# Attention in a fused AdaLN/MoE kernel: the row maxima as rows 96 and 97 of the shifted scores' operands, parted by VectorE behind the turn, with turn and projection in the products' PSUM banks

## The diff under test

The two parts of the maxima become two further contraction rows (96 and 97) of the second score product: the keys `kp` hold ones there, and the masked queries `qm` hold the turned maxima, so the selector product, `selr` and the mask are gone. TensorE turns the 16 raw maxima of a sequence into a free quarter of a `psO` bank, VectorE makes the rounded part and the rest from there, and two DMAs on the SyncE queue carry the 16 rows of each to one row of `qm`; the product waits for their landing. The turn stands at the start of a lap, the parting too; the projection writes to the last quarter of the `psO` bank, and several waits for `psM` and `psW` fall away, while `mix` now waits for `keep` of two sequences before. Query and key loads are issued apart, and two fills of expert regions move from SyncE's queue to ScalarE's.

```diff
--- before.py
+++ after.py
@@ -44,8 +44,7 @@
 C_ID = 0
 C_TRI = C_ID + P
 C_ONESB = C_TRI + P
-C_SEL = C_ONESB + P
-C_MASK = C_SEL + 4
+C_MASK = C_ONESB + P
 C_EXP = C_MASK + 4
 C_REG = C_EXP + E + 1
 C_TILE = C_REG + E + 1
@@ -69,7 +68,6 @@
     col = np.arange(32)
     for j in range(4):
         c[:, C_ONESB + 32 * j:C_ONESB + 32 * j + 32] = (col // 8 == j)[None, :]
-        c[:, C_SEL + j] = (p < 32) & (p % 8 // 2 == j)
         c[:, C_MASK + j] = (p % 32) // 8 == j
     c[:, C_EXP:C_EXP + E + 1] = np.arange(E + 1)
     c[:, C_REG:C_REG + E + 1] = np.arange(E + 1) * REGION
@@ -1119,12 +1117,15 @@
 
 
 PAIR_BUFFERS = 3
+MAX_ROW = 96
 PAIR_LOADS = 16 * 6
 
 
-def load_pair(m, sp, n, b):
-
-    for side, parts in ((m.qp[b], (0, 1, 0)), (m.kp[b], (2, 2, 3))):
+def load_pair(m, sp, n, b, sides="qk"):
+
+    for name, side, parts in (("q", m.qp[b], (0, 1, 0)), ("k", m.kp[b], (2, 2, 3))):
+        if name not in sides:
+            continue
         for r, a in enumerate(parts):
             sp.dma_start(side[32 * r:32 * r + 32].bitcast(F32),
                          m.qk_dram[a, :, bass.ds(n * PAIR, PAIR)].rearrange("(g r) t -> r g t", g=HG)
@@ -1229,7 +1230,7 @@
                 for b in range(2):
                     nc.gpsimd.memset(aT[b][:], 0.0).then_inc(cleared, 1)
                 for b in range(2):
-                    nc.gpsimd.memset(m.qm[b][:].bitcast(F32), 0.0).then_inc(m.zeroed, 1)
+                    nc.gpsimd.memset(m.qm[b][0:MAX_ROW].bitcast(F32), 0.0).then_inc(m.zeroed, 1)
                 pool.wait_ge(cleared, 2)
                 pool.wait_ge(m.zeroed, 2)
                 for n, b, i in unrolled(GROUPS, 2):
@@ -1575,11 +1576,12 @@
 
 def attention_loads(m, ctx):
 
-    m.qp, m.kp = ([m.sb(f"{x}{b}", [96, HG, PAIR], F32R, ctx) for b in range(PAIR_BUFFERS)]
-                  for x in ("qp", "kp"))
+    m.qp = [m.sb(f"qp{b}", [96, HG, PAIR], F32R, ctx) for b in range(PAIR_BUFFERS)]
+    m.kp = [m.sb(f"kp{b}", [MAX_ROW + 2, HG, PAIR], F32R, ctx) for b in range(PAIR_BUFFERS)]
     m.pair_in = m.sems(*(f"a_pair{b}" for b in range(PAIR_BUFFERS)))
-    m.qm = [m.sb(f"qm{b}", [96, HG, 4, PAIR], F32R, ctx) for b in range(2)]
+    m.qm = [m.sb(f"qm{b}", [MAX_ROW + 2, HG, 4, PAIR], F32R, ctx) for b in range(2)]
     m.qm_in = m.sems("a_qm_in0", "a_qm_in1")
+    m.max_in = m.sems("a_max_in0", "a_max_in1")
     m.qk_out = m.sems("p_qk_out0", "p_qk_out1")
     m.zeroed = m.sem("a_zeroed")
 
@@ -1594,11 +1596,31 @@
             sp.dma_start(m.qm[k % 2][rows, :, j, :].bitcast(F32), source).then_inc(m.qm_in[k % 2], 16)
 
 
+def send_max(m, sp, s, rows, ready, shifted):
+
+
+    to, half = m.qm[(s // 2) % 2], slice((s % 2) * P, (s % 2 + 1) * P)
+    if s >= 4:
+        sp.wait_ge(shifted, HG * (s - 3))
+    for w in range(2):
+        sp.wait_ge(ready, 2 * s + w + 1)
+        sp.dma_start(to[MAX_ROW + w:MAX_ROW + w + 1, :, :, half].rearrange("o g j k -> o (g j) k").bitcast(F32),
+                     rows[:, w, :].bitcast(F32)).then_inc(m.max_in[s % 2], 16)
+
+
+def max_landed(engine, m, s):
+
+    engine.wait_ge(m.max_in[s % 2], 32 * (s // 2 + 1))
+
+
 def stores_landed(m, engine):
 
 
     for b in range(2):
         engine.wait_ge(m.qk_out[b], 16 * GROUPS // 2)
+
+
+MAXIMA, BY_WO = slice(2 * P, 3 * P), slice(3 * P, 4 * P)
 
 
 def attention(m, d):
@@ -1608,23 +1630,22 @@
     with ExitStack() as ctx:
         sb = lambda n, s, dt=F32: m.sb(n, s, dt, ctx)
         two = lambda n, s, dt=F32: [m.sb(f"{n}{b}", s, dt, ctx) for b in range(2)]
-        selr = sb("selr", [P, HG, P], F32R)
         qp, kp, pair_in = m.qp, m.kp, m.pair_in
         qm, qm_in = m.qm, m.qm_in
         km = two("km", [96, HG, 4, P], F32R)
         vb = two("vb", [P, HEADS, 32])
         mneg = two("mneg", [P, HG, 4])
-        xm = two("xmx", [P, 4, HG, 2])
-        mxT = two("mxT", [P, 4, P], F32R)
+        mxT = two("mxT", [HEADS, 2, P], F32R)
         prob = [m.arena[:, b * HG * 4 * P:(b + 1) * HG * 4 * P].rearrange("p (g k) -> p g k", g=HG) for b in range(2)]
         rec = two("rec", [P, P])
         oT = two("oT", [P, P])
         ps1, ps2 = m.ps("ps1", [P, 2, 512], ctx), m.ps("ps2", [P, 2, 512], ctx)
         psM, psW = m.ps("psM", [P, 512], ctx), m.ps("psW", [P, 512], ctx)
         psO = m.ps("psAO", [P, 2, 512], ctx)
-        (cleared, made, km_pool, km_act, vb_done, scored, maxed, link, parted, turned, mxT_done, shifted,
+        cleared = m.zeroed
+        (made, km_pool, km_act, vb_done, scored, maxed, turned, mxT_done, shifted,
          exped, mixed, divided, projected, kept) = m.sems(
-            "a_cleared", "a_made", "a_km_pool", "a_km_act", "a_vb", "a_scored", "a_maxed", "a_link", "a_parted",
+            "a_made", "a_km_pool", "a_km_act", "a_vb", "a_scored", "a_maxed",
             "a_turned", "a_mxT", "a_shifted", "a_exped", "a_mixed", "a_divided", "a_projected", "a_kept")
         post = Post(m, ctx, psW, psM)
         tiles = TileTable(m, ctx, "1", post.router.indexed)
@@ -1642,19 +1663,26 @@
         with nc.Block(no_gpsimd_drain=True) as block:
             @block.sync
             def _(sp):
-                for k in range(PAIRS):
-                    ahead = k + 1
-                    if 2 <= ahead < PAIRS:
-                        if ahead >= PAIR_BUFFERS:
-                            sp.wait_ge(shifted, HG * 2 * (ahead - PAIR_BUFFERS + 1))
-                        if ahead % 2 == 0:
-                            sp.wait_ge(m.qk_out[ahead // 2 % 2], 16 * (ahead // 4 + 1))
-                        load_pair(m, sp, ahead, ahead % PAIR_BUFFERS)
+                sp.wait_ge(m.qk_out[1], 16)
+                load_pair(m, sp, 2, 2)
+                send_max(m, sp, 0, mxT[0], mxT_done, shifted)
+                for k in range(1, PAIRS):
+                    send_max(m, sp, 2 * k - 1, mxT[1], mxT_done, shifted)
+                    if PAIR_BUFFERS <= k + 1 < PAIRS:
+                        sp.wait_ge(shifted, HG * 2 * (k + 2 - PAIR_BUFFERS))
+                        load_pair(m, sp, k + 1, (k + 1) % PAIR_BUFFERS, "k")
                     if k >= 2:
                         sp.wait_ge(shifted, HG * 2 * (k - 1))
-                        load_masked(m, sp, k)
-                    if k in (2, 3):
-                        fill_region(m, sp, EARLY_FILLS + k - 2)
+                        load_masked(m, sp, k, range(3))
+                    send_max(m, sp, 2 * k, mxT[0], mxT_done, shifted)
+                    if k >= 2:
+                        load_masked(m, sp, k, (3,))
+                    if k + 2 < PAIRS:
+                        sp.wait_ge(scored, HG * 2 * (k + 3 - PAIR_BUFFERS))
+                        if k % 2 == 0:
+                            sp.wait_ge(m.qk_out[(k + 2) // 2 % 2], 16 * ((k + 2) // 4 + 1))
+                        load_pair(m, sp, k + 2, (k + 2) % PAIR_BUFFERS, "q")
+                send_max(m, sp, SEQS - 1, mxT[1], mxT_done, shifted)
                 sp.wait_ge(mixed, SEQS)
                 lead_weights(m, sp, tiles, d["W1b"], m.late_w)
                 lead_rows(m, sp, tiles, 16 * (FILLS * E + 1),
@@ -1667,19 +1695,9 @@
                     pool.wait_ge(pair_in[k % PAIR_BUFFERS], PAIR_LOADS * (k // PAIR_BUFFERS + 1))
                     wait(pool, scored, HG * (s - 1))
                     for j in range(KM_POOL):
-                        ins = nc.gpsimd.tensor_scalar(km[s % 2][:, :, j, :], kp[side(s)][:, :, tok(s)].bitcast(F32),
+                        ins = nc.gpsimd.tensor_scalar(km[s % 2][:, :, j, :], kp[side(s)][0:96, :, tok(s)].bitcast(F32),
                                                       mask(j), None, ALU.mult)
                     ins.then_inc(km_pool, 1)
-
-                def part_max(s):
-                    p = s % 2
-                    pool.wait_ge(maxed, HG * (s + 1))
-                    wait(pool, turned, s - 1)
-                    hi, lo = (xm[p][:, :, :, w] for w in range(2))
-                    mine = mneg[p][:].rearrange("p g j -> p j g")
-                    nc.gpsimd.tensor_copy(hi.bitcast(F32R), mine).then_inc(link, 1)
-                    pool.wait_ge(link, s + 1)
-                    nc.gpsimd.tensor_tensor(lo, mine, hi, ALU.subtract).then_inc(parted, 1)
 
                 def spread_v(s):
                     p = s % 2
@@ -1693,10 +1711,6 @@
                 mask_k(0)
                 mask_k(1)
                 for b in range(2):
-                    ins = nc.gpsimd.memset(mxT[b][:].rearrange("p j k -> p (j k)").bitcast(F32), 0.0)
-                ins.then_inc(cleared, 1)
-                part_max(0)
-                for b in range(2):
                     nc.gpsimd.memset(vb[b][:], 0.0)
                 nc.gpsimd.memset(post.minus_half[:], -0.5).then_inc(cleared, 1)
                 mask_k(2)
@@ -1704,8 +1718,6 @@
                 for s in range(LAPS):
                     if s == 10:
                         pool.wait_ge(m.filled, 16 * (FILLS * E + 1))
-                    if s + 1 < SEQS:
-                        part_max(s + 1)
                     if s + 3 < SEQS:
```

(78 more changed lines are left out.)

## What the kernel has to compute

```python
def attention_part(x, ...):                       # x: (32, 128, 128)
    h = _layernorm(x, ln1_g, ln1_b)
    q, k, v = jnp.split(h @ w_qkv + b_qkv, 3, axis=-1)
    q = q.reshape(B, S, 16, 8); k = k.reshape(B, S, 16, 8); v = v.reshape(B, S, 16, 8)
    scores = jnp.einsum('bqhd,bkhd->bhqk', q, k) / np.sqrt(8)
    attn = jax.nn.softmax(scores, axis=-1)
    o = jnp.einsum('bhqk,bkhd->bqhd', attn, v).reshape(B, S, D)
    x = x + o @ w_o + b_o
    ...   # layernorm, router (top 2 of 8), the experts' rows
```

## Where the time went without the edit

| what | value |
|---|---|
| median time | 768.41 us (767.07 to 774.24, 3 runs) |
| profiled execution | 769.3 us, span 767.4 us |
| PE busy in the span | 621.0 us (81%) |
| PEld, DVE, ACT, POOL busy | 486.8, 471.6, 385.1, 431.7 us |
| granted clock, mean | 0.931 |
| first and last `score` product | 352.9 us, 551.9 us |

### Profiler output for the unedited kernel

One profiled execution on the slowest core, in us unless ns is written; L12 is line 12 of the kernel. 1 busy time (PEld: TensorE's weight loads), 2 busy tenths in 40 slices (PEclk: granted clock), 3 DMA queues, 4 the chain that ended last, 5 costly groups with the idle time before them and its releaser, 6 DMA issues.

```text
span 767.4 us, 17755 instructions
## 1 busy us (share of the span) xinstructions
PE 621.0 (81%) x5559; PEld 486.8 (63%) x5559; DVE 471.6 (61%) x1514; ACT 385.1 (50%) x841; POOL 431.7 (56%) x573
## 2 busy tenths in 40 slices
PE   5788867977878738877999999999972499999885
PEld 2545445876777626644666666666641499998882
DVE  3535343664555555766687788678645387886574
ACT  4333221444444416776667777777532255664442
POOL 2755652355555567545445777877657256664453
PEclk9899996899999966997999999999995599999999
DMA  7999814655556560855493435343101798888747
GB/s 235 237 264 322 247 36 123 177 161 155 150 161 169 164 238 9 256 202 164 149 249 98 124 84 133 96 133 94 43 29 39 220 289 238 252 244 245 204 161 240
DMA packets 106298, 131.23 MB, mean 171 GB/s; under 512 B 16272, under 2 KB 83888, under 8 KB 106096
## 3 DMA queue, kind: packets, MB, share of 16 engines
q1 hardware_dynamic: 92864, 109.40, 50.8%
q0 software_dynamic: 9088, 18.76, 7.2%
q10 hardware_dynamic: 4272, 2.14, 1.0%
HBM read 80.75 MB, written 49.50 MB: 170 GB/s over the span
## 4 chain that ended last, share of the span: by engine, by line
PE 24%; issue 13%; DVE 6%; POOL 4%; another core or an unknown queue 3%; DMA 2%; SPq 1%; ACT 1%; ACTq 0%; DVEq 0%; POOLq 0%
PE psO L2058 5%; PE psA L939 5%; PE ps L1884 3%; PE psAO L1914 2%; PE ps L1894 2%; PE ps L1896 2%; PE psAO L1923 2%; POOL late_rows L358 1%; DVE fh L2094 1%; DVE fo L2081 1%; DMA kp<-qk_parts 1%; DVE mneg L1735 1%; POOL km L1670 1%; PE psT L889 1%
## 5 line engine op out<-in xcount | busy, mean ns | idle before, releaser
L948 POOL DMA_INDIRECT expert_rows<-fo,to x78 | 80.8, 1036 | 77.6 <-DVE fo L2081 51.3
L948 POOL DMA_INDIRECT expert_rows<-eo,to x78 | 76.5, 981 | 79.4 <-ACT eo L1094 58.9
L1735 DVE TENSOR_REDUCE mneg<-ps 128x4 f32<-128x512 f32 x128 | 86.4, 676 | 49.6 <-PE ps L1884 40.7
L1833 ACT ACTIVATE arena<-ps 128x512 f32<-128x512 f32 x128 | 75.3, 589 | 58.8 <-PE ps L1896 58.1
L358 POOL DMA_INDIRECT dispatch_rows<-row,index x64 | 62.8, 981 | 53.7 <-DVE index L339 35.3
L939 PE MATMUL psA<-xh,wh 128*128 128x256 f32 (+1 forms) x234 | 73.8, 315 | 14.2 <-DVE xl L925 14.1
L921 DVE CAST xh<-psT 128x256 fp32r<-128x256 f32 x78 | 32.8, 421 | 75.2 <-PE psT L889 33.4
L358 POOL DMA_INDIRECT late_rows<-row,index x64 | 64.0, 1000 | 20.3 <-issue 15.1
L1826 ACT ACTIVATE km<-kp,const 96x512 fp32r<-96x512 f32 x96 | 67.8, 713 | 4.6 <-DMA kp<-qk_parts 2.5
L1884 PE MATMUL ps<-km,qp 96*128 96x512 f32 x128 | 63.2, 498 | 6.4 <-ACT km L1826 3.8
L939 PE MATMUL psA<-xh,wl 128*128 128x256 f32 (+1 forms) x234 | 67.2, 287 | 0.0
(11 more groups left out here) (232 smaller groups left out, 1596.5 us busy)
## 6 DMA issues: line engine op xcount, KB each, us to landing
late_rows<-tail SPq DMA_DIRECT2D x17, 1040.0 KB
wb<-in_W1b SPq DMA_DIRECT2D x29, 578.0 KB
w<-in_W SPq DMA_DIRECT2D x29, 304.0 KB
qk_parts<-qk SPq DMA_DIRECT2D x8, 1024.0 KB, 4.7
qp<-qk_parts SPq DMA_DIRECT2D x48, 128.0 KB
kp<-qk_parts SPq DMA_DIRECT2D x48, 128.0 KB
qm<-qk_parts SPq DMA_DIRECT2D x192, 32.0 KB
arena<-in_W1b SPq DMA_DIRECT2D x10, 578.0 KB
```

The costliest lines, as they stand in the source:

```text
L948: pool.indirect_dma_start(out=m.ybuf, out_offset=bass.IndirectOffsetOnAxis(ap=to[b][:, a:a + 1], axis=0), in_=out[b][:, a, :], in_offset=N ...
L1735: nc.vector.tensor_reduce(mneg[s % 2][:, g, :], ps1[:, g % 2, :].rearrange("p (j k) -> p j k", j=4), AX_X, ALU.max, negate=True).then_inc( ...
L1833: nc.scalar.activation(prob[s % 2][:, g, :], ps2[:, g % 2, :], ACT.Exp, scale=ATT_SCALE).then_inc(exped, 1)
```

## Forecast, written ahead of the run

The prediction took TensorE to bound the attention laps: 1.05 us less a lap over 32 laps gives 34 us, the start pays about 3 back, so 768.4 - 34 + 3 = 737 us, 80% range 726 to 751.

## On the chip

| | median | runs |
|---|---|---|
| kernel before | 770.92 us | 10 |
| kernel changed | 789.98 us (780.38 to 797.18) | 10 |

What follows compares the result with a forecast made beforehand.

Steps and rivals of the forecast that it cites:

- TensorE sets the pace, so four products of 0.24 us a lap are 0.96 us: Attention laps: TensorE, busy 75.7 of 80 us, sets the pace; removing four selector products saves 0.96 us a lap.
- The margin kept for other engines: Attention laps: not all of 1.2 us comes back, as three engines stand close together; laps 1.05 us shorter, 5.45 to 5.55.
- GpSimd's parting leaves the path: TensorE's turn of the maxima no longer waits for GpSimd's parting behind its scatters, worth 0.2 to 0.3 us in the mean.
- VectorE's relief: On VectorE in each lap, the spreading of 0.67 us gives way to two small operations, together some 0.35 us.
- The start pays 3 us back: Start of the attention: first maxima travel behind a pair's loads and fills compete with them, costing about 3 us.
- The way to the slower side: SyncE's queue: twelve loads make maxima 4.1 us late in 16 pairs, losing 66 us, about 800 us; slower chance 0.04.

## Afterwards

### Why the prediction was wrong

The prediction said 737 us, 726 to 751, and faster with a chance of 0.92. The kernel took 789.98 us, 2.1% more than before (1.0168 to 1.026).

**The main cause is the 64 small transfers that carry the maxima to rows 96 and 97.** They stand in SyncE's queue between the loads of keys and queries, and the queue stops at each until VectorE has made the maxima. The changed kernel with the transfers and the waits for them left out, and the exponential scaled to a thousandth so that the values stay finite, took 767.92 us (ratio to the kernel before 0.9952), 22 us less than with them. It is not that the maxima come late: in the whole attention the shifted products waited 1.0 us for them. What comes late is the load behind them. The twelve loads of masked queries of pair 2 (sequences 4 and 5) began 9.7 us ahead of their first use before, and 6.7 us ahead after; they met two fills of 2 MB each, nine issues took 7.54 us, three more had to wait for the next maxima and left 3.6 us after TensorE was ready, and TensorE stood for 11.6 us. That lap took 19.94 us instead of 5.53. With the transfers left out the loads began 10.4 us ahead, and that lap took 5.39 us with the DMA engines just as full (a share of 1.04 in both).

The long lap took both, fills and transfers. With the fills moved to an earlier stage the changed kernel took 774.68 us, 15.3 us less; but the kernel before with its fills moved to ScalarE's queue took 771.85 us, as without that (ratio 1.0012, 0.9975 to 1.0048), and the changed kernel without transfers stood the same fills in laps of 5.4 us. No run issued the transfers from another queue, so the share of their place in SyncE's queue and that of their own traffic and landing are told apart by the trace alone. The Trainium skill, "DMA: Bandwidth & Descriptors", section "Anatomy of one DMA — SWDGE (gpsimd) path", says that the DMA engines do not wait on semaphores and that any such wait happens on the issuing sequencer; it says so on the path of GpSimd's queue. If it is so for SyncE's queue too, a waiting transfer holds back all that its sequencer would issue next, and the trace agrees: the masked loads began 3.0 us closer to their first use than before (6.7 us against 9.7).

**"TensorE sets the pace, so four products of 0.24 us a lap are 0.96 us" failed.** The kernel before with these 128 products left out took 767.06 us, ratio 0.9965: 3 us, where the prediction counted 31 us for them and 34 for all. In laps without the routing's work four products were worth 0.47 us (5.53 to 5.06), and where that work begins they were worth 2.3 us in one cycle of four laps (26.46 to 24.18). In the twenty laps behind it, where normalisation and routing ride along in full, they were worth 0.25 us in all: four laps took 26.39 us before, and 26.21 and 26.74 without the products, while TensorE's busy time fell from 25.0 to 23.5 and 22.8 us. A busy share of 95% was read as a bound. The Trainium skill, "Perfetto Trace Analysis", section "Identifying the Most-Contended Engine", warns that matmul busy time is not a good measure of how close a kernel is to its roofline, because TensorE's instructions are pipelined. The trace agrees that they are: a product shown as 0.39 us starts 0.24 us behind the one ahead.

**The margin kept for other engines, "laps of 5.45 to 5.55 us", was mis-sized.** It came from busy sums of 4.7 to 5.1 us a lap. But engines in order wait for each other inside a lap: in two cycles of the kernel before, TensorE's turn stood 2.5 us for GpSimd's parting, and 3.5 us once the products were gone. The best that the change reached in those laps, without its transfers, was 25.45 us for four laps, 6.36 each, and 188.0 us from first to last turn of the maxima against 199.8: 11.7 us of the 34.

**That GpSimd's parting leaves the path was right in direction.** In the kernel before, the turn waited for it 1.2 to 1.3 us in one lap of four, 6.2 us in all. Without the transfers that lap took 6.33 us instead of 7.01; with the products alone left out it took 7.6. VectorE's relief was smaller than estimated: its two operations take 0.28 us each, 0.56 us for the 0.67 us of the spreading, not 0.35.

**"The start pays 3 us back" was the right place with the wrong size.** The fills were named there as competing with the maxima; together with the transfers they cost about 15 us, and through the loads, not the maxima.

**The way to the slower side** was seen in the same queue, but the wrong way round: twelve loads ahead of the maxima, 4.1 us late in each pair, 800 us. In the changed kernel the maxima held up the loads, not the loads the maxima. That its 800 us lie near the measured 790 is luck.

What stays open: which wait holds the laps with routing at 6.4 to 6.7 us. Taking 0.65 us a lap off GpSimd in the kernel before gave a ratio of 0.9974 (0.994 to 1.0008); moving the projection behind the row sums, where TensorE no longer waits early for VectorE's division, gave 4 us by medians, not clear of the noise, and only turned that wait (13.3 us) into one for the maxima (8.5 us). Taking both TensorE's products and GpSimd's spreading away from the kernel before gave 778.33 us, at a lower clock (0.906 against 0.931). The 11.7 us that the trace of the kernel without transfers shows between the first and the last turn are a ratio of only 0.9952, some 4 us, in the timed runs. Two figures tell part of the way: in that trace the first turn stands 3.9 us later than in the kernel before (360.89 against 356.99 us), and the traced execution took 761.43 us where the median is 767.92. Of the 14.9 us between turns 11 and 31 (143.35 us changed, 128.42 without transfers), 10.3 went with the fills moved early as well (133.07 us). How much is late loads and how much the lower clock wasn't separated: GpSimd waited 7.1 us for keys there, against none without the transfers, and the clock was 0.94 instead of 1.00 from 410 to 550 us.

### What to carry to other kernels

Be wary of a transfer that waits for a computed value in the queue that prefetches: before adding one, write down what is issued behind it, and by how much those loads move towards their first use. Here taking such transfers out gave 22 us; issuing them from another queue, the likely remedy, was not tried. And before pricing removed work by an engine's busy share, look at a cycle of laps: where the laps differ by 2 us with what rides in them (5.19 to 7.48 us here), chains of waits between the engines set them, and a run with the work simply left out tells its worth (some 3 us here, not 31).

### What the runs showed of the hardware

In some of the kernels with less work on TensorE its clock was lower, too. The kernel before held a granted clock of 1.00 from 410 to 550 us with TensorE busy 133.0 of 140 us. Without the selector products two cycles of four laps read 0.93 and 0.94 and two between them 1.00, with less of GpSimd's work too one cycle read 0.89, and in the changed kernel the 140 us read 0.94. Behind the gap of 11.6 us the clock read 0.50 (1.2 GHz) for 8 us; there a shifted product took 0.80 us for 0.40, and `mix` 1.94 us for 1.08. Less work alone does not bring it down, however: the changed kernel without transfers was busy only 119.9 of the same 140 us (columns: window, length; busy time and count of PE, PEld, DVE, ACT, POOL; granted clock, DMA share, GB/s):

```profile
410.00:550.00 140.00, 119.93 (x1807) 80.10 (x1802) 110.68 (x397) 105.52 (x202) 97.52 (x159) 1.00 0.47 102
```

It kept 1.00 throughout. The Trainium skill, "TensorE: Matmul & The Clock Gate", section "What's actually happening", says that the default state is throttled and activity releases it; the half rate behind the gap of 11.6 us agrees.

Loads also took longer to issue while another queue's fills ran: in the changed kernel nine masked loads took 7.54 us on SyncE's queue beside the fills of ScalarE's, against 3.09 us later without fills; in the kernel before with only the fills moved to ScalarE's queue, twelve took 6.10 us against 4.12. The later nine (start, duration, issue):

```profile
441.91 3.09 SPq L1596 DMA_DIRECT2D qm<-qk_parts  x9
```
